# Attention and a quantised layer on one core: affine instructions between exps, side blocks emptied in their own step, maxima complete a step earlier

## The diff under test

- ScalarE's affine instructions (normalising the next element's rows, normalising the last element's rows, scaling and rounding them) no longer stand together at the end of a step. Each has a slot behind one exp of the step, and the pairs are spread over steps 21 to 36 in place of 21 to 33.
- VectorE's side work has slots too. The emptying of a side block (`add`, `quantT`, `finish`) moves from the step after into the step in which TensorE writes it, behind the fourth fill or, where a step has fewer, behind all of them (`LAST_SLOT`).
- `AHEAD` goes from 8 to 7: the last fill of a unit's maxima is taken in the seventh step of a group, and the fills of the following unit begin in the eighth step and not in the ninth.

```diff
-AHEAD = 8
+AHEAD = 7
 EARLY = sum(FILLS_AT[AHEAD:])
...
+LAST_SLOT = 9
 VECTOR_SIDE = {
-    4: [("aggr", 0), ("aggr", 1)], 5: [("sums", 1)], 6: [("shift", 0)], 10: [("scale", 1)],
-    16: [("add", 0), ("row_stats", 0), ("row_stats", 1)], 17: [("row_aggr", 0)],
-    19: [("shift_rows", 0), ("add", 1), ("row_stats", 2), ("row_stats", 3)], 20: [("row_aggr", 1)],
...
-    26: [("shift_rows", 2), ("quantT", 0), ("row_aggr", 3)],
-    28: [("amax", 2), ("row_scale", 2), ("shift_rows", 3)], 29: [("finish", 0), ("sums", 0)],
-    31: [("quantT", 1), ("amax", 3), ("row_scale", 3)], 34: [("scale", 0)], 35: [("finish", 1)],
-    36: [("quantT", 2)], 38: [("finish", 2)], 40: [("quantT", 3)], 42: [("finish", 3)],
+    4: [(0, "aggr", 0), (1, "aggr", 1)], 5: [(0, "sums", 1)], 6: [(0, "shift", 0)], 11: [(0, "scale", 1)],
+    15: [(LAST_SLOT, "add", 0)],
+    16: [(0, "row_stats", 0), (1, "row_stats", 1), (2, "row_aggr", 0)],
+    18: [(3, "add", 1)],
...
+    25: [(0, "row_stats", 6), (1, "row_stats", 7), (LAST_SLOT, "quantT", 0)],
+    26: [(0, "amax", 1), (1, "row_scale", 1), (2, "shift_rows", 2), (2, "row_aggr", 3)],
+    28: [(0, "shift_rows", 3), (3, "finish", 0)], 29: [(0, "sums", 0)],
+    30: [(0, "amax", 2), (1, "row_scale", 2), (3, "quantT", 1)],
+    34: [(0, "amax", 3), (1, "row_scale", 3), (3, "finish", 1)],
+    35: [(0, "scale", 0), (LAST_SLOT, "quantT", 2)], 37: [(LAST_SLOT, "finish", 2)],
+    39: [(LAST_SLOT, "quantT", 3)], 41: [(LAST_SLOT, "finish", 3)],
 }
...
 SCALAR_SIDE = {
-    7: [("norm", 0), ("norm", 1)], 8: [("norm", 2), ("norm", 3)], 9: [("norm", 4), ("norm", 5)],
-    10: [("norm", 6), ("norm", 7)],
-    21: [("rows", 0)], 24: [("quant", 0), ("rows", 1)], 27: [("quant", 1), ("rows", 2)],
-    30: [("quant", 2), ("rows", 3)], 33: [("quant", 3)],
+    7: [(1, "norm", 0), (2, "norm", 1)], 8: [(1, "norm", 2), (2, "norm", 3)], 9: [(1, "norm", 4), (2, "norm", 5)],
+    10: [(1, "norm", 6), (2, "norm", 7)],
 }
+for j_ in range(4):
+    SCALAR_SIDE[21 + 4 * j_] = [(1, "rows", 2 * j_), (2, "rows", 2 * j_ + 1)]
+    SCALAR_SIDE[24 + 4 * j_] = [(0, "scaled", 2 * j_), (1, "scaled", 2 * j_ + 1), (2, "quant", j_)]
...
+            def affine(body, kind, n):
+                if kind == "norm" and body.ahead:
+                    normalise(body.b + 1, n)
+                elif kind == "rows" and body.tail:
+                    normalise_rows(body.b - 1, n)
+                elif kind == "scaled" and body.tail:
+                    scale_to_int8(body.b - 1, n)
+                elif kind == "quant" and body.tail:
+                    quantise(body.b - 1, n)
...
-                        exps(b, g, ci, range(0, 2))
...
-                        exps(b, g, ci, range(2, GH))
+                        for i in range(GH):
+                            exps(b, g, ci, [i])
...
+                            for slot, kind, n in SCALAR_SIDE.get((g, ci), []):
+                                if slot == i:
+                                    affine(body, kind, n)
...
                         for k, f in enumerate(fills):
                             take_max(bf, gf, f)
-                            for kind, n in extra[k:k + 1]:
+                            for slot, kind, n in extra:
+                                if slot == k:
+                                    side(body, g, kind, n)
+                        for slot, kind, n in extra:
+                            if slot >= len(fills):
                                 side(body, g, kind, n)
-                        for kind, n in extra[len(fills):]:
-                            side(body, g, kind, n)
                         if ci == AHEAD - 1 and fills:
                             negate_max(bf, gf)
```

More of the change, by code:

```diff
@@ L120 @@
 SIDE = {at(t): [x] for t, x in SIDE.items()}
+LAST_SLOT = 9
 VECTOR_SIDE = {
-    2: [("stats", 0), ("stats", 1), ("stats", 2), ("stats", 3)],
-    3: [("stats", 4), ("stats", 5), ("stats", 6), ("stats", 7)],
-    4: [("aggr", 0), ("aggr", 1)], 5: [("sums", 1)], 6: [("shift", 0)], 10: [("scale", 1)],
-    16: [("add", 0), ("row_stats", 0), ("row_stats", 1)], 17: [("row_aggr", 0)],
-    19: [("shift_rows", 0), ("add", 1), ("row_stats", 2), ("row_stats", 3)], 20: [("row_aggr", 1)],
-    22: [("add", 2), ("row_stats", 4), ("row_stats", 5), ("amax", 0), ("row_scale", 0)],
-    23: [("shift_rows", 1), ("row_aggr", 2)],
-    25: [("add", 3), ("row_stats", 6), ("row_stats", 7), ("amax", 1), ("row_scale", 1)],
-    26: [("shift_rows", 2), ("quantT", 0), ("row_aggr", 3)],
-    28: [("amax", 2), ("row_scale", 2), ("shift_rows", 3)], 29: [("finish", 0), ("sums", 0)],
-    31: [("quantT", 1), ("amax", 3), ("row_scale", 3)], 34: [("scale", 0)], 35: [("finish", 1)],
-    36: [("quantT", 2)], 38: [("finish", 2)], 40: [("quantT", 3)], 42: [("finish", 3)],
+    2: [(0, "stats", 0), (1, "stats", 1), (2, "stats", 2), (2, "stats", 3)],
+    3: [(0, "stats", 4), (0, "stats", 5), (1, "stats", 6), (1, "stats", 7)],
+    4: [(0, "aggr", 0), (1, "aggr", 1)], 5: [(0, "sums", 1)], 6: [(0, "shift", 0)], 11: [(0, "scale", 1)],
+    15: [(LAST_SLOT, "add", 0)],
+    16: [(0, "row_stats", 0), (1, "row_stats", 1), (2, "row_aggr", 0)],
+    18: [(3, "add", 1)],
+    19: [(0, "shift_rows", 0), (0, "row_stats", 2), (1, "row_stats", 3), (2, "row_aggr", 1)],
+    21: [(LAST_SLOT, "add", 2)],
+    22: [(0, "shift_rows", 1), (1, "row_stats", 4), (2, "row_stats", 5), (3, "amax", 0), (4, "row_scale", 0)],
+    23: [(0, "row_aggr", 2)], 24: [(3, "add", 3)],
+    25: [(0, "row_stats", 6), (1, "row_stats", 7), (LAST_SLOT, "quantT", 0)],
[5 more added lines that the diff above has]
+    39: [(LAST_SLOT, "quantT", 3)], 41: [(LAST_SLOT, "finish", 3)],
 }
@@ L141 @@
 SCALAR_SIDE = {
-    7: [("norm", 0), ("norm", 1)], 8: [("norm", 2), ("norm", 3)], 9: [("norm", 4), ("norm", 5)],
-    10: [("norm", 6), ("norm", 7)],
-    21: [("rows", 0)], 24: [("quant", 0), ("rows", 1)], 27: [("quant", 1), ("rows", 2)],
-    30: [("quant", 2), ("rows", 3)], 33: [("quant", 3)],
-}
+    7: [(1, "norm", 0), (2, "norm", 1)], 8: [(1, "norm", 2), (2, "norm", 3)], 9: [(1, "norm", 4), (2, "norm", 5)],
+    10: [(1, "norm", 6), (2, "norm", 7)],
+}
+for j_ in range(4):
+    SCALAR_SIDE[21 + 4 * j_] = [(1, "rows", 2 * j_), (2, "rows", 2 * j_ + 1)]
+    SCALAR_SIDE[24 + 4 * j_] = [(0, "scaled", 2 * j_), (1, "scaled", 2 * j_ + 1), (2, "quant", j_)]
 SCALAR_SIDE = {at(t): x for t, x in SCALAR_SIDE.items()}
-POOL_SIDE = {5: [("power", 0)], 18: [("power2", 0)], 21: [("power2", 1)], 24: [("power2", 2)], 27: [("power2", 3)],
+POOL_SIDE = {5: [("power", 0)], 18: [("power2", 0)], 21: [("power2", 1)], 25: [("power2", 2)], 27: [("power2", 3)],
              30: [("join", 0)], 36: [("join", 1)], 39: [("join", 2)], 43: [("join", 3)]}
@@ L755, in normalise @@
                                      scale=rstd[:, s:s + 1]).then_inc(xn_ready, 1)
[L757 to L765, removed]
@@ L767, in quantise, with normalise_rows @@
-            def quantise(n, j):
[L769 to L774, removed]
+            def normalise_rows(n, k):
+                j, s = divmod(k, 2)
+                if s == 0:
+                    act.wait_ge(shift2_ready, 4 * n + j + 1)
+                    if positive(5 * (4 * n + j)):
+                        act.wait_ge(rows_step, 5 * (4 * n + j))
+                nc.scalar.activation(xn2[:, s, :], res[:, k, :], ACT.Identity, bias=shift2[:, k:k + 1],
+                                     scale=rstd2[:, k:k + 1]).then_inc(rows_step, 1)
@@ L775, in quantise, with scale_to_int8 @@
+            def scale_to_int8(n, k):
+                j, s = divmod(k, 2)
+                if s == 0:
+                    act.wait_ge(scale_step, 3 * (4 * n + j + 1))
+                nc.scalar.activation(xn2[:, s, :], xn2[:, s, :], ACT.Identity, bias=magic[:, 0:1],
+                                     scale=row_inv[:, s:s + 1]).then_inc(rows_step, 1)
+            def quantise(n, j):
+                act.wait_ge(rows_step, 5 * (4 * n + j) + 4)
                 nc.scalar.activation(quant_8[j % 2][:, :, :], xn2[:, :, :], ACT.Identity, bias=magic[:, 1:2])\
@@ L783, in run @@
                     for ci in range(NC):
-                        exps(b, g, ci, range(0, 2))
[L785 to L790, removed]
-                        exps(b, g, ci, range(2, GH))
+                        for i in range(GH):
+                            exps(b, g, ci, [i])
+                            if i == 1 and ci == 2 and g > 0:
+                                copy_o(b, g - 1, 1)
+                            elif i == 1 and ci == 2 and body.tail:
+                                copy_o(b - 1, GROUPS - 1, 1)
+                            if i == 1 and ci == 6:
+                                copy_o(b, g, 0)
+                            for slot, kind, n in SCALAR_SIDE.get((g, ci), []):
+                                if slot == i:
+                                    affine(body, kind, n)
                         gs, cs = (g, ci - 1) if ci > 0 else (g - 1, NC - 1)
@@ L798, in run @@
```

(9 more changed lines are left out.)

## What the kernel has to compute

```python
def attn(x, Wq, Wk, Wv, Wo):          # 16 heads of 16 columns, causal
    q, k, v = (split_heads(x @ W.T) for W in (Wq, Wk, Wv))
    q, k = rope(q), rope(k)
    score = where(causal, einsum('bqd,bkd->bqk', q, k), -inf)
    a = softmax(score / sqrt(16))
    return join_heads(einsum('bqk,bkd->bqd', a, v)) @ Wo.T

def ffn(lhs, rhs):                     # int8 by rows of lhs, columns of rhs
    ls = maximum(max(abs(lhs), axis=2), 1e-12) / 127
    rs = maximum(max(abs(rhs), axis=0), 1e-12) / 127
    q_l = clip(round(lhs / ls), -127, 127)
    q_r = clip(round(rhs / rs), -127, 127)
    return (q_l @ q_r) * ls * rs

x = x + attn(layernorm(x))
x = x + ffn(layernorm(x), rhs)
```

## Where the time went without the edit

| | |
|---|---|
| median of three runs | 1544.14 us (1538.02 to 1544.98) |
| the profiled execution | 1541.68 us, its span 1539.2 us |
| TensorE matmul busy | 1243.8 us, 81% of the span |
| VectorE busy | 997.8 us, 65% |
| ScalarE busy | 894.1 us, 58% |
| GpSimd busy | 795.2 us, 52% |
| granted TensorE clock, mean | 0.953 of full speed |

### One profiled run, no edit

One profiled execution on the slowest core, in us unless ns is written; L12 is line 12 of the kernel. 1 busy time (PEld: TensorE's weight loads), 2 busy tenths in 40 slices (PEclk: granted clock), 3 DMA queues, 4 the chain that ended last, 5 costly groups with the idle time before them and its releaser, 6 DMA issues.

```text
span 1539.2 us, 30193 instructions
## 1 busy us (share of the span) xinstructions
PE 1243.8 (81%) x7925; PEld 544.5 (35%) x8064; DVE 997.8 (65%) x1960; ACT 894.1 (58%) x1985; POOL 795.2 (52%) x822
## 2 busy tenths in 40 slices
PE   4369998898888888888887988888888988989754
PEld 2123333343433334343333433333343433434212
DVE  6477665767666766767666676576757686677604
ACT  2107665757556675666656575575755666666743
POOL 3682828374561928447291654718375381921212
PEclk9789999999999999999999999999999999999986
DMA  3356273634527164551735346271554527261121
GB/s 129 86 111 94 66 114 94 120 78 79 115 82 140 46 105 103 100 115 51 123 102 103 90 74 120 79 136 52 93 108 96 110 60 130 74 130 16 38 56 50
DMA packets 108310, 141.28 MB, mean 92 GB/s; under 512 B 18160, under 2 KB 70640, under 8 KB 108144
## 3 DMA queue, kind: packets, MB, share of 16 engines
q1 hardware_dynamic: 105072, 138.73, 43.1%
q10 hardware_dynamic: 3072, 0.53, 0.2%
HBM read 78.38 MB, written 34.60 MB: 73 GB/s over the span
## 4 chain that ended last, share of the span: by engine, by line
PE 48%; issue 11%; DVE 11%; ACT 9%; SPq 7%; DMA 6%; POOL 5%; ACTq 2%; DVEq 0%; POOLq 0%
PE o_bank L561 12%; PE scores L544 11%; PE max_bank L579 9%; PE side_bank L598 6%; DVE maxima L834 4%; ACT probs L708 4%; SPq L388 4%; PE side_bank L613 4%; PE side_bank L603 3%; DMA stack_q<-no_max 3%; PE max_bank L576 3%; ACT xn L772 2%; POOL parts L1107 2%; DVE ff_out L948 1%; DVE res L896 1%
## 5 line engine op out<-in xcount | busy, mean ns | idle before, releaser
L834 DVE TENSOR_REDUCE maxima<-max_bank 128x1 f32<-128x512 f32 (+4 forms) x1248 | 759.7, 644 | 455.7 <-PE max_bank L579 398.0
L708 ACT ACTIVATE probs<-scores 128x512 f32<-128x512 f32 (+3 forms) x1536 | 672.9, 492 | 433.5 <-PE scores L544 356.5
L544 PE MATMUL scores<-stack_q,stack_k 128*128 128x512 bf16 (+3 forms) x1460 | 476.7, 332 | 79.7 <-ACT probs L708 58.3
L1132 POOL TENSOR_SCALAR_AFFINE_SELECT probs<-probs 128x512 f32<-128x512 f32 x256 | 165.8, 648 | 555.2 <-ACT probs L708 554.3
L579 PE MATMUL max_bank<-stack_k,stack_q 128*128 128x512 bf16 (+3 forms) x1473 | 437.7, 334 | 8.1 <-DVE maxima L834 5.0
L561 PE MATMUL o_bank<-probs,v_unit 128*32 128x512 f32 (+3 forms) x3072 | 333.3, 507 | 15.8 <-POOL probs L1132 8.3
L544 PEld LDWEIGHTS scores<-stack_q,stack_k 128*128 128x128 bf16 x1536 | 149.5, 99 | 387.5 <-ACT probs L708 254.6
L576 PE MATMUL max_bank<-mask,ident_b 128*128 128x128 bf16 (+2 forms) x736 | 182.8, 248 | 59.7 <-DMA stack_q<-no_max 29.6
L579 PEld LDWEIGHTS max_bank<-stack_k,stack_q 128*128 128x128 bf16 x1536 | 151.6, 100 | 107.9 <-DVE maxima L834 28.7
L576 PEld LDWEIGHTS max_bank<-mask,ident_b 128*128 128x128 bf16 x736 | 72.9, 99 | 143.2 <-DVE maxima L834 75.8
L561 PEld LDWEIGHTS o_bank<-probs,v_unit 128*32 128x32 f32 x3072 | 61.5, 109 | 132.7 <-issue 76.6
(11 more groups left out here) (78 smaller groups left out, 1084.8 us busy)
## 6 DMA issues: line engine op xcount, KB each, us to landing
stack_q<-q_scratch SPq DMA_DIRECT2D x192, 128.0 KB
stack_k<-k_scratch SPq DMA_DIRECT2D x192, 128.0 KB
q_scratch<-parts SPq DMA_DIRECT2D x32, 384.0 KB, 2.6
k_scratch<-parts SPq DMA_DIRECT2D x32, 384.0 KB, 2.5
xt<-x SPq DMA_DIRECT2D x8, 1024.0 KB, 5.8
swapped<-raw_q SPq DMA_DIRECT2D x64, 128.0 KB, 4.9
swapped<-raw_k SPq DMA_DIRECT2D x64, 128.0 KB, 2.2
attn<-o_raw SPq DMA_DIRECT2D x128, 64.0 KB
```

Of the source, the lines that this page charges most:

```text
L544: nc.tensor.matmul(scores[step % RING][:, 0:w], stack[1][g][:, i, P * kb:P * (kb + 1)], stack[0][g][:, i, q0:q0 + w], start=True, stop=Tru ...
L708: nc.scalar.activation(probs[ci % PROB_TILES][:, i, 0:w], scores[step % RING][:, 0:w], ACT.Exp, scale=float(DK) ** -0.5).then_inc(exp_done, 1)
L834: nc.vector.tensor_reduce(maxima[:, part, qb, h0:h0 + heads], bank, AX.X, ALU.max)\
L1132: nc.gpsimd.affine_select(out=block_, in_=block_, compare_op=ALU.is_ge, fill=zero, base=0, pattern=[[0, GH], [1, P]], channel_multiplier=-1)\
```

## Measured

The kernel now needs 3.7% more time.

The changed kernel takes 1596.95 us (median of four runs, 1594.67 to 1601.46) against 1542.93 us of the kernel before, measured with it: 1.0371 of the time before, 95% interval 1.0348 to 1.0393. It is slower by 54 us, where 24 us less were forecast.

The account below looks back on a forecast made before the run. TensorE was taken to set the pace, busy about 152 of 181 us per batch element. Removed waits of 85 us, less 22 and 36 us of load waits, left 27, taken as 24: 1520 us, range 1497 to 1541.

Parts of the forecast that it names:

- What the change removes: TensorE's waits: some 50 us for VectorE's side-block emptying, 28 us for exps, 8.3 us before the maxima's block; together 85 us.
- That two loads would not move: Third unit's and next element's first loads start no earlier; first fills wait about 5 us and some 6 us an element.
- for the run 58 us more were forecast: Whole-run load waits at first fills: 22 us more for the third unit, some 36 us for the next element's first.
- That leaves 27 us: Balance over the run: 85 us of removed waits less 22 and 36 us of load waits; 24 us taken.
- The way named to the slower side, 1558 us: Both loads stall TensorE fully, removed waits return as exp waits: 50 us saved, 64 lost; slower by over 0.5%: 0.11.
- That the savings before the load are swallowed: At the next element's first load, the 4 to 5 us saved in the seven steps before it are lost to waiting.

## Afterwards

### Why the prediction was wrong

The main cause of the 54 us is that the change asks for each unit's first fill one step earlier, while in two units of four the load of the unit's queries and keys lands when it did. TensorE takes its work in order, so it stands until the load is there, and the engines that live on its scores stand with it. The load waits rose from 29.6 to 93.5 us in the run. With `AHEAD` put back, and with it the old step for the first fill, all else of the change kept, the kernel took 1498.87 us; with the new `AHEAD` alone 1600.38 us; with the early first fill but the two late loads left out 1488.84 us.

- **What the change removes: right.** Some 50 us of waits for VectorE to empty the side block were forecast to go nearly all, 28 us of waits for exps, and 8.3 us before the block of the maxima. The side-block rows for VectorE fell from 54.2 to 6.7 us (the releasers listed in the groups, summed), the waits for exps from 58.3 to 32.6, the last to 0.0: 81 us of the 85 forecast. The 54.2 leaves out the one wait at the end of the run for `attn`, 16.9 us before and 16.8 after. As a saving of time, though, 85 us was too much, loads or not: with `AHEAD` put back the new slots made the kernel 42 us faster, and most of the rest came back as waits for GpSimd's mask ahead of the matmuls that add the values, 37.2 us in place of 8.3.
- **That two loads would not move: right, and nearly in size.** Waits of about 5 and 6 us in an element were forecast and 5.18 and 5.87 us measured; for the run 58 us more were forecast, in place of them came 63.9.
- **"That leaves 27 us": the step that failed.** This balance of 85 us saved against 58 lost charged a load wait with its own length only. Two terms were missing. The first is the clock: behind the waits of 5.18 and 5.87 us TensorE resumed at half its clock (granted 0.50 to 0.56, some 4 us long). TensorE was busy 36.4 us longer than in the kernel without the two loads, and 37.4 us longer than in the one with `AHEAD` put back, for the same matmuls. The Trainium skill, in "TensorE: Matmul & The Clock Gate", section "HAM oscillation — how this bites in real kernels", describes this, waits for DMA after which the next piece of work starts at the low clock; for the load waits the trace agrees, with 0.50 behind the wait of 5.18 us and 1.00 behind one of 1.80 us before the change.
- **The second missing term: the rows of the maxima.** Their block comes one step after the first fill now, and so one more step after the load has landed. In one element of each kernel, ScalarE sent them 4.7 us before the sync engine began to issue the next unit's load in the kernel before (657.44 against 662.14), and 2.5 us after it in the changed kernel (683.47 against 680.98). They took up to 9.0 us to land there against at most 4.3 before, and the scores waited 36.8 us for them in the run against 2.9. In the same element of the changed kernel, rows sent beside a load took 7.7 to 9.0 us and rows with no load beside them 1.9 to 2.3. In the kernel without the two loads, where the next units' loads remain, it was 7.2 to 8.8 against 1.9 to 2.1. So the long landings go with the load beside them; what holds the rows up there is not shown. It is not the main cause: with the two loads left out this wait stayed at 37.6 us and the kernel took 1488.84 us.
- **The sum with both terms.** 81 us removed stand against 63.9 of load waits, 33.9 of waits for the rows and 36.4 of half clock, 134 us: a loss of 53, beside the 60 between the two profiled spans. The sum leaves out smaller waits, among them 9.8 us more for GpSimd's mask and 14.1 us less of the fills for VectorE, and takes the busy time against another kernel than the one before, so part of the agreement is luck. The cleaner account is against the kernel with only `AHEAD` put back, whose trace lacks no record: 101.9 us of span, of them 37.4 of busy time and 64.5 of idle time, in which 58.6 more of load waits and 33.9 of waits for the rows stand against 19.1 less for the mask. The way named to the slower side, 1558 us, counted 64 us lost in the loads and lacked the same two terms.
- **That the savings before the load are swallowed: right, and larger.** Adding the slots to the kernel with the new `AHEAD` alone brought 3 us (1600.38 to 1596.95), while load waits grew by 23.9 us, waits for the rows by 20.8 and busy time by 15.1.

Completing the maxima at the seventh step, the purpose of the one number, did no harm that shows: with that kept, the first fill put back in its old step and the three fills between spread over earlier steps, the kernel took 1484.79 us.

### What to carry to other kernels

Before a consumer is moved earlier, look up when its load lands and what fixes that time. Here one first fill already waited 1.8 us for its load, and the step that it moved up, with the time saved ahead of it, came back as waiting. Price a wait on TensorE with what follows it: here the half clock behind the load waits cost 36 us beside 81 us of waiting. Where one number sets two places in a schedule (here the step in which maxima are complete and the step of the next first fill), take them apart: with only the fill back in its old step, and the fills between spread over earlier steps, the kernel was 112 us faster (1596.95 to 1484.79), and the other place showed no cost.

### What the runs showed of the hardware that was not expected

- The length of a wait alone does not tell what it does to TensorE's clock. After 5.18 and 5.87 us of idle time the granted clock was 0.50, after 1.80 us in the kernel before it was 1.00; but after waits of 2.69 and 1.98 us for the maxima's rows it was 0.56 and 0.50, although it stood at 1.00 and 0.98 up to the end of those waits.
- A small transfer took some four times as long where a large one was being issued: in one element of the changed kernel the maxima's rows (8 KB each) took 7.7 to 9.0 us to land beside a load and 1.9 to 2.3 us with none beside them; in the kernel before, where they were sent at most 0.7 us after a load's first issue, 1.8 to 4.3. The Trainium skill, in "DMA: Bandwidth & Descriptors", section "Queues, rings and completion order", says that a DMA engine takes turns between the queue rows that have work. By that alone, rows on ScalarE's queue need not wait for most of a large load on the sync engine's. The trace does not bear that out: they landed up to 9.0 us after their issue, and no run shows why.
